# A state-space stage with its chunk work put in another order

### Which function is being tuned?

```python
x = x + attn_a(layernorm(x)); x = x + ffn(layernorm(x))
x = x + attn_b(layernorm(x)); x = x + ffn(layernorm(x))
# attn_b: 1024 inner channels, 16 heads of 64, a state of 16, one group
gate, xBC, dt = split(hidden @ W_in)
xBC = silu(causal_conv_4_taps(xBC) + conv_b)
x, B, C = split(xBC)
dt = softplus(dt + dt_bias); dA = exp(-exp(A_log) * dt)
for t in range(T):                      # the scan
    h = h * dA[t] + (dt[t] * x[t]) outer B[t]
    y[t] = h @ C[t] + D_skip * x[t]
y = y * silu(gate)
y = y * rsqrt(mean(y * y) + 1e-5) * norm_w
out = y @ W_out
```

### What was edited?

The order of the work inside a block is changed on all engines; the arithmetic stays the same. `to_state` moves ahead of the output projection. The projection of a block's last chunk moves from the convolution of the next block into that block's first chunk, whose `from_chunk` is cut in parts. `y_hi` and `y_lo` are made in two halves. GpSimd makes both spreads for the first three segment sums of a block, makes the spreads ahead of weighing B, and does the skip of the first chunk before its fourth spread. The norm of the next block's input moves from the chunk loop to the convolution. The store of the last chunk's output row moves into the next block. The diff, cut to its core:

```diff
     gates = [(0, 0), (1, 0), (0, 1), (1, 1), (2, 0), (2, 1), (3, 0), (3, 1)]
-    gates_before_last = gates.index((3, 0))
-    order = [("conv", 0), ("out", -1), ("conv", 1), ("gate", 0, 0), ("conv", 2), ("gate", 1, 0), ("conv", 3),
-             ("cb", 0), ("conv", 4), ("gate", 0, 1), ("conv", 5), ("gate", 1, 1), ("conv", 6), ("gate", 2, 0),
-             ("conv", 7), ("conv", 8), ("gate", 2, 1), ("gate", 3, 0), ("gate", 3, 1),
+    FIRST_SPREADS = 3
+    order = [("conv", 0), ("conv", 1), ("gate", 0, 0), ("conv", 2), ("gate", 1, 0), ("conv", 3), ("cb", 0),
+             ("conv", 4), ("gate", 0, 1), ("conv", 5), ("gate", 1, 1), ("conv", 6), ("gate", 2, 0),
+             ("conv", 7), ("conv", 8), ("gate", 2, 1), ("gate", 3, 0), ("gate", 3, 1), ("out", -1),
              ("out", 0), ("out", 1), None, ("turn", 0), ("out", 2)]
...
-                def spread_low(b, q, p):
+                def spread_la(b, q, p):
                     pool.wait_ge(seg_done, J * PARTS * b + PARTS * q + p + PRIME)
+                    if q == 0 and p < FIRST_SPREADS:
+                        pool.tensor_tensor(
+                            spread[0][:, :, :], upto[:, :].unsqueeze(1).to_broadcast([P, PART, P]),
+                            la_hi[:, q, p * PART:(p + 1) * PART].bitcast(F32).unsqueeze(2).to_broadcast([P, PART, P]),
+                            ALU.mult).then_inc(first_spread, 1)
                     pool.tensor_tensor(
...
                     pool.wait_ge(la_made, b + 1)
-                    spread_low(b, 0, 0)
-                    spread_low(b, 0, 1)
+                    spread_la(b, 0, 0)
+                    pool.wait_ge(veps_made, b + 1)
+                    pool.tensor_tensor(rstd[:, :], veps[:, :], neg_half[:, 0:J], ALU.pow).then_inc(rstd_made, 1)
+                    spread_la(b, 0, 1)
+                    spread_la(b, 0, 2)
+                    skip(b, 0)
+                    spread_la(b, 0, 3)
                     weigh_b(b, 0)
-                    spread_low(b, 0, 2)
-                    spread_low(b, 0, 3)
-                    skip(b, 0)
                     for q in range(J):
                         if q < J - 1:
-                            spread_low(b, q + 1, 0)
-                            spread_low(b, q + 1, 1)
-                            if q == 2:
-                                pool.wait_ge(veps_made, b + 1)
-                                pool.tensor_tensor(rstd[:, :], veps[:, :], neg_half[:, 0:J],
-                                                   ALU.pow).then_inc(rstd_made, 1)
-                            spread_low(b, q + 1, 2)
+                            spread_la(b, q + 1, 0)
+                            spread_la(b, q + 1, 1)
+                            spread_la(b, q + 1, 2)
                             weigh_b(b, q + 1)
-                            spread_low(b, q + 1, 3)
+                            spread_la(b, q + 1, 3)
                             skip(b, q + 1)
...
                     act.wait_ge(squared, c + 1 + PRIME)
-                    act.wait_ge(y_turned, c + 1 + PRIME)
                     act.wait_ge(out_done, c + PRIME)
-                    act.activation(y_hi[:, :], inside[:, :], ACT.Copy).then_inc(yhi_made, 1)
+                    for half in range(2):
+                        cols = slice(half * 512, (half + 1) * 512)
+                        act.wait_ge(y_turned, 2 * c + half + 1 + PRIME)
+                        act.activation(y_hi[:, cols], inside[:, cols], ACT.Copy).then_inc(yhi_made, 1)
...
                 with act.Fori(0, BLOCKS) as b:
-                    steps = [(fill, 0), (silu, 0), (fill, 1), (store_tok, 0), (step_logs, 0), (open_gate, (0, 0)),
+                    steps = [(fill, 0), (silu, 0), (fill, 1), (open_gate, (0, 0)), (store_tok, 0), (step_logs, 0),
                              (silu, 1), (fill, 2), (open_gate, (1, 0)), (store_tok, 1), (fill, 3), (silu, 2),
                              (store_tok, 2), (fill, 4), (silu, 3), (open_gate, (0, 1)), (store_tok, 3),
                              (fill, 5), (silu, 4), (open_gate, (1, 1)), (store_tok, 4),
                              (fill, 6), (silu, 5), (open_gate, (2, 0)), (store_tok, 5),
                              (fill, 7), (silu, 6), (store_tok, 6), (fill, 8), (silu, 7), (open_gate, (2, 1)),
-                             (store_tok, 7)]
+                             (silu, 8), (open_gate, (3, 0)), (store_tok, 7), (open_gate, (3, 1)), (store_tok, 8)]
                     for i, (step, n) in enumerate(steps):
                         if i >= 1 and pending and (pending[0] < first_out_piece or i % 4 == 1):
                             with act.If(b < 1):
                                 w_high(pending.pop(0))
                         step(b, n)
-                    spread_high(b, 0, 0)
-                    silu(b, 8)
+                    tail_decays(b)
                     seg_to_mix(b, 0, 0)
-                    spread_high(b, 0, 1)
-                    tail_decays(b)
-                    store_tok(b, 8)
                     seg_to_mix(b, 0, 1)
-                    spread_high(b, 0, 2)
+                    growth(b, 0)
                     seg_to_mix(b, 0, 2)
                     spread_high(b, 0, 3)
-                    growth(b, 0)
                     seg_to_mix(b, 0, 3)
-                    open_gate(b, (3, 0))
-                    open_gate(b, (3, 1))
                     for q in range(J - 1):
                         spread_high(b, q + 1, 0)
+                        seg_to_mix(b, q + 1, 0)
                         spread_high(b, q + 1, 1)
-                        seg_to_mix(b, q + 1, 0)
+                        seg_to_mix(b, q + 1, 1)
                         spread_high(b, q + 1, 2)
-                        seg_to_mix(b, q + 1, 1)
                         square_y(b, q)
+                        seg_to_mix(b, q + 1, 2)
                         spread_high(b, q + 1, 3)
-                        seg_to_mix(b, q + 1, 2)
                         high_y(b, q)
...
                     dve.wait_ge(across_done, c + 1 + PRIME)
+                    dve.wait_ge(inside_done, c + 1 + PRIME)
                     dve.wait_ge(skip_made, c + 1 + PRIME)
                     dve.tensor_tensor(y[:, q, :], y[:, q, :], inside[:, :], ALU.add).then_inc(inside_read, 1)
                     dve.wait_ge(inside_read, c + 1 + PRIME)
-                    dve.wait_ge(gate_made, 2 * J * b + (gates_before_last if q < J - 1 else 2 * J) + PRIME)
+                    dve.wait_ge(gate_made, 2 * J * (b + 1) + PRIME)
                     dve.tensor_tensor(y[:, q, :], y[:, q, :], gate[:, q, :], ALU.mult).then_inc(gated, 1)
...
                     convolve(b, 0)
-                    with dve.If(b > 0):
-                        add_out(b - 1, J - 1)
                     convolve(b, 1)
                     log_terms(b)
                     convolve(b, 2)
                     time_steps(b)
                     convolve(b, 3)
                     mask_cb(b)
-                    for n in range(4, CONV_TILES):
-                        convolve(b, n)
+                    convolve(b, 4)
+                    normalize(b + 1)
+                    convolve(b, 5)
+                    convolve(b, 6)
+                    apply_norm(b + 1)
+                    convolve(b, 7)
+                    convolve(b, 8)
+                    scale_x(b, 0)
                     weigh_mix(b, 0, 0)
-                    scale_x(b, 0)
                     weigh_mix(b, 0, 1)
                     weigh_mix(b, 0, 2)
                     weigh_c(b, 0)
                     weigh_mix(b, 0, 3)
-                    for q in range(J):
-                        if q < J - 1:
-                            weigh_mix(b, q + 1, 0)
+                    for q in range(J - 1):
+                        weigh_mix(b, q + 1, 0)
                         gated_y(b, q)
-                        if q < J - 1:
-                            weigh_mix(b, q + 1, 1)
-                            weigh_mix(b, q + 1, 2)
-                            gate_eps(b, q)
-                            y_low(b, q)
-                            next_state(b, q)
-                            scale_x(b, q + 1)
-                            weigh_c(b, q + 1)
-                            weigh_mix(b, q + 1, 3)
-                        else:
-                            next_state(b, q)
-                            with dve.If(b < BLOCKS - 1):
-                                low_u(b + 1)
-                            gate_eps(b, q)
-                            y_low(b, q)
+                        weigh_mix(b, q + 1, 1)
+                        next_state(b, q)
+                        scale_x(b, q + 1)
+                        weigh_mix(b, q + 1, 2)
+                        gate_eps(b, q)
+                        y_low(b, q)
+                        weigh_mix(b, q + 1, 3)
+                        weigh_c(b, q + 1)
                         if q:
                             add_out(b, q - 1)
-                        if q == 1:
```

(141 more changed lines are left out.)

### Where does the old version spend its time?

One profiled execution on the slowest core, in us unless ns is written; L12 is line 12 of the kernel. 1 busy time (PEld: TensorE's weight loads), 2 busy tenths in 40 slices (PEclk: granted clock), 3 DMA queues, 4 the chain that ended last, 5 costly groups with the idle time before them and its releaser, 6 DMA issues. The chain is left out here.

```text
span 1992.4 us, 27551 instructions
## 1 busy us (share of the span) xinstructions
PE 1797.6 (90%) x9912; PEld 1257.8 (63%) x9912; DVE 1256.9 (63%) x1339; ACT 1071.9 (54%) x1714; POOL 459.7 (23%) x324
## 2 busy tenths in 40 slices
PE   7978999999999987999977899889898988799998
PEld 5743334444444445888855677777777767688886
DVE  5869999999999973433447555555545555243443
ACT  4568888989988854322226633543553453242221
POOL 5652102001001104401124330131033033261110
PEclk9989999999999998999978878967966987799999
DMA  3772212214212104211123001000000100331110
GB/s 102 217 227 57 67 45 57 70 43 116 61 28 78 25 28 151 84 41 63 64 85 102 1 12 54 1 12 26 29 1 22 43 1 12 131 114 64 63 42 21
DMA packets 62217, 122.45 MB, mean 61 GB/s; under 512 B 10896, under 2 KB 11024, under 8 KB 61968
## 3 DMA queue, kind: packets, MB, share of 16 engines
q1 hardware_dynamic: 62096, 120.73, 20.0%
HBM read 93.19 MB, written 27.39 MB: 61 GB/s over the span
## 5 line engine op out<-in xcount | busy, mean ns | idle before, releaser
L691 DVE TENSOR_TENSOR at_sums<-at_sums,at_probs 128x2048 f32<-128x2048 f32 x224 | 540.5, 2413 | 23.6 <-ACT at_probs L657 1.8
L657 ACT ACTIVATE at_probs<-at_lg 128x1024 f32<-128x1024 f32 x431 | 419.6, 1038 | 53.0 <-PE at_lg L773 46.0
L773 PE MATMUL at_lg<-q_stack,k_stack 128*128 128x512 f32 x1024 | 306.6, 418 | 37.2 <-ACT at_probs L657 25.7
L773 PEld LDWEIGHTS at_lg<-q_stack,k_stack 128*128 128x128 f32 x1024 | 175.7, 190 | 212.7 <-ACT at_probs L657 145.9
L1136 PE MATMUL f_gu_ps<-f_u_hi,f_gu_hi 128*128 128x512 f32 x704 | 281.1, 399 | 7.0 <-ACT f_gu_hi L1014 4.1
L1136 PE MATMUL f_gu_ps<-f_u_lo,f_gu_hi 128*128 128x512 f32 x704 | 280.9, 399 | 0.0
L784 PE MATMUL at_pv<-at_probs,v_all 128*32 128x512 f32 x2048 | 246.0, 598 | 0.0
L1075 DVE SCALAR_TENSOR_TENSOR f_h<-f_gu_ps,f_scale,f_act_g 128x512 f32<-128x512 f32 x88 | 66.0, 750 | 205.1 <-ACT f_act_g L1023 204.9
L1023 ACT ACTIVATE f_act_g<-f_gu_ps,f_scale 128x512 f32<-128x512 f32 x88 | 60.5, 688 | 209.4 <-PE f_gu_ps L1136 209.4
L1136 PEld LDWEIGHTS f_gu_ps<-f_u_hi,f_gu_hi 128*128 128x128 f32 x704 | 134.1, 190 | 40.6 <-issue 6.0
L1136 PEld LDWEIGHTS f_gu_ps<-f_u_lo,f_gu_hi 128*128 128x128 f32 x704 | 134.1, 190 | 32.6
(11 more groups left out here) (225 smaller groups left out, 3124.2 us busy)
## 6 DMA issues: line engine op xcount, KB each, us to landing
q_stack<-qk_turned SPq DMA_DIRECT2D x64, 256.0 KB, 5.9
stage<-w_ffn SPq DMA_DIRECT2D x11, 768.0 KB, 7.8
f_stage<-w_ffn SPq DMA_DIRECT2D x11, 512.0 KB, 3.7
qk_turned<-qkv_rot_hi SPq DMA_DIRECT2D x4, 1280.0 KB, 5.0
qk_turned<-qkv_rot_lo SPq DMA_DIRECT2D x4, 1280.0 KB, 8.7
stage<-w_ffn SPq DMA_DIRECT2D x9, 512.0 KB, 3.6
qkv_x<-x SPq DMA_DIRECT2D x16, 256.0 KB, 4.5
k_stack<-qk_turned SPq DMA_DIRECT2D x16, 256.0 KB, 5.5
```

What stands on the lines that cost most here:

```text
L657: act.activation(wide, lg[:, low:high + 1, :].rearrange("p h t -> p (h t)"), ACT.Exp, scale=SCALE).then_inc(exp_done, 1)
L691: dve.tensor_tensor(acc[:, :], first, probs[:, k % RING, :], ALU.add).then_inc(added, 1)
L773: last = pe.matmul(lg[:, bank, :], k_stack[:, u % KV_HEADS, s * P:(s + 1) * P], q_stack[u % 2][:, 2 * half + h, :], start=True, stop=True)
```

### How fast was the old version?

| | before |
|---|---|
| time, median of 3 runs | 1991.45 us (1991.39 to 1994.2) |
| the profiled execution: its own time / its span | 1994.11 / 1992.4 us |
| TensorE busy | 1797.6 us, 90% |
| VectorE busy | 1256.9 us, 63% |
| ScalarE busy | 1071.9 us, 54% |
| GpSimd busy | 459.7 us, 23% |
| mean granted TensorE clock | 0.917 |

### What was predicted before the run?

TensorE was taken to set the pace in the state-space stage. Per block, 10 us of idle and 5 us of clock less 1 us for the convolution net 14 us, 56 in four: 1991.45 - 56 = 1935 us, range 1902 to 1974.

### Faster or slower?

Run time went down by 4.6%.

| | before | after |
|---|---|---|
| time, median | 1991.65 us (1991.39 to 1994.2, 4 runs) | 1901.7 us (1897.66 to 1903.46, 4 runs) |
| ratio to before | 1 | 0.9543 (95% interval 0.9526 to 0.956) |
| span of the profiled execution | 1992.4 us | 1899.3 us |
| TensorE busy | 1797.6 us | 1727.2 us |
| mean granted TensorE clock | 0.917 | 0.955 |

A forecast was written before the change was run, and what follows sets the result against it.

The forecast's parts named there:

- both waits: TensorE's idle before a chunk, 1.52 and 1.07 us; with the state product ahead of the projection both should go.
- 10 of 12.9 us of idle time a block: TensorE idle before segment sums and in-chunk products: 12.9 us a block, of which 10 us were taken as gone.
- 1 us a block against that for the convolution: Cost in the convolution: it loses the carried projection as filler while tile 0 passes ScalarE and VectorE, about 1 us.
- the clock's cost: In-chunk products at the lower clock, 3.1 us in each of three chunks; somewhat over half back, 5 us a block.
- The 155 us that it gave for a block: Length given for each of the four blocks of the state-space stage, about 155 us.
- The slower side that it named: GpSimd queues, convolution start stalls TensorE, clock stays low: 3 us lost a block, 2003 us; slower by over 0.2%: 0.09.

### Why was the prediction wrong in size and right in kind?

The main cause: in the kernel before, TensorE stood still for 1.52 and 1.07 us before the third and the fourth chunk of a state-space block (0.69 to 1.70 and 1.07 us before the second), its granted clock fell behind that to the lower of its two levels, and it did most of the chunk at half speed: the third chunk of the third block took 26.6 us at a mean clock of 0.68, and 16.4 us at 1.00 after the change. The change takes nearly all of these stops away. With the stops filled by useless matmuls, and the old order kept, the kernel took 1932.4 us in place of 1992.8; with one wait put back into the changed kernel it took 2012.7 us in place of 1901.7, of which about 31 us are the waits themselves.

- The prediction said that the state product, put ahead of the output projection, takes both waits out of the way of a chunk. Right: with that move alone undone, the changed kernel took 1993.5 us, as before the change. It is needed, and not enough: alone in the kernel before it gave 1955.5 us, and there a wait of 0.93 us for the low part of y remained before the third chunk.
- It took 10 of 12.9 us of idle time a block as gone before the segment sums and the products inside a chunk. Right: 38.7 us in three blocks became 8.2 us, so 10.2 us a block went.
- It set 1 us a block against that for the convolution. Too small: the waits for the first tile and one of the gates came to 17.5 us in three blocks, 4.3 us a block more than before. Idle time as a whole fell by only 4.6 us in the third block, where 9 us had been summed.
- It said that somewhat over half of the clock's cost would come back, 5 us a block. This is the step that failed: the term was about a quarter of what was measured. In the third block TensorE's busy time fell by 20.1 us with the same work, and the block's clock rose from 0.81 to 0.94. Two things were left out. The lower clock was charged to the products inside the chunk alone (3.1 us a chunk), while the products with the state (4.07 us against 2.34), the segment sums and the first eight of the projection's 24 matmuls (0.43 us from start to start, against 0.23 us behind them) ran under it too. And the forecast kept part of the fall, since it let the clock follow from how near the products stand to the dense work, and priced the stops and the clock as two separate things; with the stop gone, a whole chunk passed at 1.00, in 16.4 us in place of 26.6.
- By the terms as they came out, the third block gained 4.6 + 20.1 = 24.7 us, where 14 us had been summed. Four blocks at 14 us gave 1935 us with a lower bound of 1902 us; measured were 1901.7 us. Over the four blocks 36 us of idle time and 20 us of the clock had been forecast; 21 us of idle time and 68 us of busy time went. (The 155 us that it gave for a block were too few, 164 to 175 us from start to start; the sum does not use them.)
- The slower side that it named, queues on GpSimd and a stalled convolution with the clock low throughout, did show its second part (the convolution's idle time), but the clock was 0.93 in the chunks of the third block.

The Trainium skill, "TensorE: Matmul & The Clock Gate", in its table of terms, puts the penalty of throttled time at that time times the share of the clock that is withheld. The trace comes near that. In the third block a mean clock of 0.81 over 164.4 us is 62.5 us at the lower level, and 0.94 over 139.7 us is 16.8 us. By the page's rule half of the 45.7 us between them, an estimate of 22.9 us, would be the gain; 20.1 us of busy time went (the mean clocks are rounded). The same page, under "A second HAM failure mode: psum-queue depth-cycling", tells of a kernel whose short idle times between groups of matmuls set the clock swinging between its levels; the runs here show that happen (0.68 over a chunk behind stops of 1.52 and 1.07 us), and show that filling the idle times ends it in the chunk behind them (1.00).

What is open: the halves of y, the spreads on GpSimd and the move of the norm into the convolution were not taken out one by one. That the halves close the wait which the early state leaves is read from the trace (0.93 us before the third chunk without them; with them 0.40 us or none in eleven of the twelve later chunks, and 1.13 us in one), not shown by a run of its own. The carried projection is measured: with it back in the convolution the kernel took 1917.1 us, so it is worth 15 us of the 90.

### What carries over to other kernels?

Where the granted clock falls in a stretch, look for the stops of TensorE before it (and, where there is none, for a run of narrow matmuls), and price a stop by all the work which then runs at the lower clock, not by its own length: here some 31 us of waits cost 111 us. To learn whether a stop matters, put useless matmuls into it and see if the kernel gets faster; that takes a few lines and no new order. And when one of several waits that end together is removed, check for the next one behind it: here the early state alone gave 36 us, the rest of the change without it nothing, and both together 90 us.

### What was not expected of the hardware?

A stop far shorter than the work around it was enough. Behind 0.93 us (the low part of y in one piece) the clock was 0.71 over the chunk, behind 1.13 us it was 0.70, while behind 0.40 us and behind 2.39 us of narrow matmuls in place of a stop the chunk ran at 1.00 and at 0.92. These are the cases that the traces show; no limit between them is claimed, and the last stop before a chunk is not all that counts. In the first chunk of the changed kernel's third block the clock was 0.50 from 1413.5 to 1423.5 us, behind stops of 0.71 us among the split products and 0.27 us before the product with the state. With the state product moved alone, the second chunk of the third block had 0.37 us right before it, and stops of 0.69 and 0.71 us in the 8 us before that; its 32 products took 7.08 us, at 0.50.

The clock fell without a stop as well: at the end of the changed kernel's third block it was 0.59 and 0.73 in two slices of 2.5 us, through both of which TensorE was busy, up to 1471.4 us with narrow matmuls alone.

And 120 added matmuls of 128x512 made the kernel before 60 us faster.
